# A graph layer with residual norm on one core: each accumulating matmul as two over half the rows, into two PSUM banks

## The chip, the cores and the metric

The kernel runs on one core of one Trainium2 chip. The metric is device time in microseconds (us), the median of the runs. The engines named below are TensorE (PE; its weight loads are listed apart as PEld), VectorE (DVE), ScalarE (ACT), GpSimd (POOL) and SyncE (SP), which issues nearly all the transfers.

## What is computed

`adj` is a 10000 x 10000 float32 matrix with few nonzero entries, treated as dense. `x` and `item` are 10000 x 128.

```
h   = item @ W_item.T + b_item            # 10000 x 128
b   = x @ W_user.T + b_user               # 10000 x 128
y   = x + relu(adj @ h + b)
out = (y - mean(y)) / sqrt(var(y) + 1e-5) # along the 128 features
```

The work is `adj @ h`: 10000 x 10000 x 128 multiply-adds on 400 MB of `adj`.

## The kernel before, in words

The matmuls of this product are issued in the rounded format fp32r. `adj` and `h` are each split into a high part (rounded to fp32r) and a low part (what is left), and a product is the sum of three: high x high, low `h` x high `adj`, high `h` x low `adj`.

Users are worked in 20 groups, 19 of 512 (WIDE) and a last one of 272 (NARROW). Items are worked in 20 tiles of 4 chunks of 128 items; the last tile has 2 full chunks, the 16 left-over items (packed with their low parts into one matmul, L319) and one chunk that is not items but the users' own `x` against `W_user`. One group accumulates the transposed result, 128 features x 512 users, in one PSUM bank, `acc[parity]`; groups alternate between two banks. In `tile_product` (L307 to L323) a full tile is 12 matmuls of 128 rows x 512 columns: for each of 4 chunks one with `h_hi` (L315) and one with `h_lo` (L316) on `adj_hi`, then 4 with `h_hi` on `adj_lo` (L321). Every matmul has its own 128x128 weights.

SP loads `adj`, 1 MB a tile, into a ring of 5 buffers (`load_adj`), a buffer being free once its low part is made. ScalarE rounds a tile into `adj_hi` (`split_hi`, L380) when the tile has landed and TensorE is done with the tile four back (PART_RING = 4). VectorE subtracts to make `adj_lo` (`split_lo`, L505). TensorE waits for `hi_made` and then for `lo_made`. So up to four tiles stand ready ahead of TensorE.

The epilogue of a group is done during the next one, at fixed tiles of each engine's order: relu with the user bias on ScalarE after tile 4's cast (L402), the add of `x` on VectorE at tile 5 (L518), four transposes on TensorE before tile 7's matmuls (`turn_back`, L331), statistics on VectorE at tiles 8 and 9, the deviation on ScalarE at 11, reciprocal and shift on VectorE at 12 and 13, the normalising on ScalarE at 15 (L415), the store by SP at tile 2 of the group after. After the last group these run one after the other.

In group 0 the projection of items into `h` (`project_items`, L299, into a ring of 4 PSUM buffers `h_ps`) stands between the tiles: four tiles ahead before the first product, then 16 more, each in front of a tile's product. VectorE adds the bias (L486), ScalarE and GpSimd split `h`. Groups 2 to 17 run in a hardware loop over pairs.

Of the kernel before, what the change touches and what calls it, by code (L numbers as in the profile page):

```python
# [22 lines left out]
ALU = mybir.AluOpType  # L23
ACT = mybir.ActivationFunctionType

P = 128
N_USER = 10000
N_ITEM = 10000
HID = 128
# [4 lines left out]
GROUPS = N_USER // WIDE + 1  # L34
# [5 lines left out]
PER_TILE = 4  # L40
TILES = (FULL + 2) // PER_TILE
LAST = TILES - 1
# [9 lines left out]
PART_RING = 4  # L52
ITEM_RING = 4
H_RING = 4
H_PS_RING = 4
LEAD = 4
WARM = 5


RELU_AT = 4  # L60
ADD_X_AT = 5
TURN_AT = 7
# [13 lines left out]
def width(g):  # L76

    return NARROW if isinstance(g, int) and g == GROUPS - 1 else WIDE
# [24 lines left out]
def chunk(t, c):  # L103

    if t < LAST:
        return t * PER_TILE + c
    return USER if c == AT_USER else t * PER_TILE + c - AT_FULL
# [12 lines left out]
def gnn_kernel(nc, adj_t, adj_tail, x_t, adj_narrow, tail_narrow, x_narrow, item_t, weights, out):  # L120
    with ExitStack() as ctx:  # L121
# [3 lines left out]
        def psum(name, shape):  # L125
            return ctx.enter_context(nc.psum_tensor(name, shape, F32))

        def sem(name):
            return ctx.enter_context(nc.semaphore(name))

        adj = sb("adj", [P, ADJ_RING, PER_TILE, WIDE])
        adj_hi = sb("adj_hi", [P, PART_RING, PER_TILE, WIDE], F32R)
        adj_lo = sb("adj_lo", [P, PART_RING, PER_TILE, WIDE], F32R)
        tail_in = sb("tail_in", [P, WIDE])
        tail_pack = sb("tail_pack", [P, WIDE], F32R)
        xg = sb("xg", [P, WIDE])
        h_hi = sb("h_hi", [P, USER + 1, HID], F32R)
        h_lo = sb("h_lo", [P, USER + 1, HID], F32R)
# [18 lines left out]
        bias_user = w_all[:, 2 * HID:2 * HID + 1]  # L157
        b_item = w_all[:, 2 * HID + 1:2 * HID + 2]

        acc = [psum(f"acc{i}", [P, 512]) for i in range(2)]  # L160
        z_ps = psum("z_ps", [P, BLOCKS, HID])
        h_ps = [psum(f"h_ps{i}", [P, PER_TILE, HID]) for i in range(H_PS_RING)]
        bias_ps = psum("bias_ps", [P, HID])

        adj_landed = [sem(f"adj_landed{i}") for i in range(ADJ_RING)]
        half_landed = sem("half_landed")
# [20 lines left out]
        hi_made = sem("hi_made")  # L187
        lo_made = sem("lo_made")
        tile_done = sem("tile_done")
        relu_done = sem("relu_done")  # L190
        z_added = sem("z_added")
        z_turned = sem("z_turned")
# [85 lines left out]
        @block.tensor  # L278
        def _(pe):
            def warm_up():  # L280

                pe.wait_ge(ident_ready, 1)
                for b in range(WARM):
                    nc.tensor.matmul(z_ps[:, b % BLOCKS, :], ident[:, :], ident[:, :], start=True, stop=True)

            def spread_bias():

                pe.wait_ge(weights_landed, 16)
                nc.tensor.matmul(bias_ps[:, :], b_item.to_broadcast([P, P]), ident[:, :],
                                 start=True, stop=True).then_inc(bias_spread, 1)  # L290

            def project_items(t):

                pe.wait_ge(item_landed[t % ITEM_RING], 16 * (t // ITEM_RING + 1))
                if t >= H_PS_RING:
                    pe.wait_ge(h_full_made, t - H_PS_RING + 1)
                n = full_chunks(t)
                for c in range(n):
                    mm = nc.tensor.matmul(h_ps[t % H_PS_RING][:, c, :], items[:, t % ITEM_RING, c * P:c * P + P],  # L299
                                          w_item, start=True, stop=True)  # L300
                if t == LAST:
                    pe.wait_ge(items_tail_landed, 16 * len(PACKS))
                    mm = nc.tensor.matmul(h_ps[t % H_PS_RING][:, n, :], items_tail, w_item,
                                          start=True, stop=True)
                mm.then_inc(h_product, 1)

            def tile_product(g, t, parity):  # L307
                s = t % PART_RING
                u = width(g)
                into = acc[parity][:, 0:u]  # L310
                for places, steps in parts(g, t):
                    pe.wait_ge(hi_made, steps)
                    for c in places:
                        k = chunk(t, c)
                        nc.tensor.matmul(into, h_hi[:, k, :], adj_hi[:, s, c, 0:u], start=(k == 0), stop=False)  # L315
                        nc.tensor.matmul(into, h_lo[:, k, :], adj_hi[:, s, c, 0:u], start=False, stop=False)  # L316
                    pe.wait_ge(lo_made, steps)
                    if t == LAST and AT_USER in places:
                        nc.tensor.matmul(into, h_pack[:, :], tail_pack[:, 0:u], start=False, stop=False)  # L319
                    for c in places:  # L320
                        mm = nc.tensor.matmul(into, h_hi[:, chunk(t, c), :], adj_lo[:, s, c, 0:u],  # L321
                                              start=False, stop=(t == LAST and c == PER_TILE - 1))
                mm.then_inc(tile_done, 1)  # L323

            def turn_back(g):

                pe.wait_ge(z_added, g + 1)
                if later(g, 1):
                    pe.wait_ge(out_ready, g)
                for b in range(blocks(g)):  # L330
                    mm = nc.tensor.transpose(z_ps[:, b, :], z_t[:, b * P:b * P + P], ident[:, :])  # L331
                mm.then_inc(z_turned, 1)

            def group(g, parity):
                if later(g, 2):
                    pe.wait_ge(relu_done, g - 1)
                for t in range(TILES):
                    if t == TURN_AT:
                        turn_back(g - 1)
                    tile_product(g, t, parity)  # L340

            warm_up()
            spread_bias()
            for t in range(LEAD):
                project_items(t)
            for t in range(TILES):
                if t >= 1 and t + LEAD - 1 < TILES:
                    project_items(t + LEAD - 1)
                if t == LAST:
                    pe.wait_ge(w_lo_made, 1)  # L350
                    pe.wait_ge(h_pack_made, 1)
                pe.wait_ge(h_lo_made, t + 1)
                tile_product(0, t, 0)
            pe.wait_ge(pads_ready, 1)
            group(1, 1)
            with pe.Fori(1, LOOP_PAIRS + 1) as i:
                group(2 * i, 0)
                group(2 * i + 1, 1)
            group(GROUPS - 2, 0)
            group(GROUPS - 1, 1)  # L360
            turn_back(GROUPS - 1)

        @block.scalar
        def _(act):
# [29 lines left out]
                nc.scalar.copy(h_hi[:, t * PER_TILE:t * PER_TILE + n, :],  # L394
                               h_full[:, t % H_RING, 0:n, :]).then_inc(h_hi_made, 1)

            def relu(g, parity):
                act.wait_ge(tile_done, (g + 1) * TILES)
                if later(g, 1):
                    act.wait_ge(z_turned, g)  # L400
                u = width(g)
                nc.scalar.activation(z_t[:, 0:u], acc[parity][:, 0:u], ACT.Relu,  # L402
                                     bias=bias_user).then_inc(relu_done, 1)

            def deviation(g):
                act.wait_ge(moments_done, g + 1)
# [12 lines left out]
            def group(g, parity):  # L419
                for t in range(TILES):  # L420
                    split_hi(g, t)
                    if t == RELU_AT:
                        relu(g - 1, 1 - parity)
                    if t == STD_AT:
                        deviation(g - 1)
                    if t == NORM_AT:
                        normalise(g - 1)
# [17 lines left out]
                group(2 * i + 1, 1)  # L445
            group(GROUPS - 2, 0)
            group(GROUPS - 1, 1)
            relu(GROUPS - 1, 1)
            deviation(GROUPS - 1)
            normalise(GROUPS - 1)  # L450

# [27 lines left out]
        def _(dve):  # L479
# [28 lines left out]
            def split_lo_half(half):  # L508
# [3 lines left out]
                nc.vector.tensor_tensor(adj_lo[:, 0, a:b, :], adj[:, 0, a:b, :],  # L512
                                        adj_hi[:, 0, a:b, :].bitcast(F32), ALU.subtract).then_inc(lo_made, 1)

            def add_x(g):
                dve.wait_ge(relu_done, g + 1)
                u = width(g)
                nc.vector.tensor_tensor(z_t[:, 0:u], z_t[:, 0:u], xg[:, 0:u], ALU.add).then_inc(z_added, 1)  # L518
# [22 lines left out]
                nc.vector.scalar_tensor_tensor(out=shift[:, :], in0=moments[:, :, 0], scalar=-1.0,  # L541
                                               in1=rstd[:, :], op0=ALU.mult, op1=ALU.mult).then_inc(shift_done, 1)

            def group(g):
                for t in range(TILES):
                    split_lo(g, t)
                    if t == ADD_X_AT:
                        add_x(g - 1)
                    if t == STATS_AT:
                        statistics(g - 1)  # L550
                    if t == MOMENTS_AT:
                        aggregate(g - 1)
                    if t == RSTD_AT:
                        reciprocal(g - 1)
                    if t == SHIFT_AT:
                        mean_shift(g - 1)
# [1 line left out]
            nc.vector.memset(tail_in[:, :], 0.0).then_inc(tail_in_zeroed, 1)  # L558
            nc.vector.memset(eps[:, :], EPS).then_inc(pads_ready, 1)
            dve.wait_ge(bias_spread, 1)  # L560
            nc.vector.tensor_copy(bias_item[:, :], bias_ps[:, :]).then_inc(bias_ready, 1)
            dve.wait_ge(bias_ready, 1)
            for t in range(LEAD):
                add_item_bias(t)
# [2 lines left out]
            for t in range(1, TILES):  # L567
                split_lo(0, t)
                if t + LEAD - 1 < TILES:
                    add_item_bias(t + LEAD - 1)  # L570
            group(1)
            with dve.Fori(1, LOOP_PAIRS + 1) as i:
                group(2 * i)
                group(2 * i + 1)
            group(GROUPS - 2)
            group(GROUPS - 1)
            add_x(GROUPS - 1)
            statistics(GROUPS - 1)
            aggregate(GROUPS - 1)
# [33 lines left out]
```

## Time and profile before

| | us |
|---|---|
| median of 3 runs | 1103.01 (1102.78 to 1103.82) |
| the profiled execution | 1102.25 |
| its span, first to last instruction | 1100.5 |
| busy: PE, PEld | 1089.7 (99%), 908.1 (83%) |
| busy: DVE, ACT, POOL | 944.2 (86%), 807.5 (73%), 57.8 (5%) |
| moved by DMA | 417.15 MB, mean 379 GB/s |

The profile shows one execution. A matmul's length runs from its start to the modelled end of its output, so matmuls in a row overlap, and their pitch, from start to start, is what they take of TensorE's time. The granted clock is that of TensorE as a share of 2.4 GHz. The idle time that a row shows in brackets stands ahead of the instruction, with the engine that ended it. Starts are in us from the start of the span.

### The profile page before, as it was taken

The page shows a single profiled execution, that of the slowest core. Times are in us where ns is not written, and L with a number is a line of the kernel's source. Part 1 is how long each engine was busy: PE and PEld are TensorE (multiplying, and loading weights), DVE is VectorE, ACT ScalarE, POOL GpSimd, SP SyncE. Part 2 cuts the span into 40 slices and gives each one's busy share as a digit, 9 for nine tenths or more (in the row PEclk, how much of TensorE's full clock was granted, in tenths as well). Part 3 has the DMA queues.
Part 4 walks back from the last instruction along what each step waited for, and adds up shares of the span by engine and source line. Part 5 has one row for each costly group of instructions (what it writes and reads, how often), then busy time and mean ns, then how long its engine had stood idle before and what let it go on. Part 6 is the DMA issues. An engine that isn't in the chain of part 4 may idle for free. (4 is left out here: it accounts for less than half of the span.)

```text
span 1100.5 us, 14565 instructions
## 1 busy us (share of the span) xinstructions
PE 1089.7 (99%) x5009; PEld 908.1 (83%) x5009; DVE 944.2 (86%) x682; ACT 807.5 (73%) x584; POOL 57.8 (5%) x29
## 2 busy tenths in 40 slices
PE   8999999999999999999999999999999999999997
PEld 7878888888888888888888888888888888888887
DVE  6889988888888888888888888888888888888876
ACT  5677877777777777777777777676767777777765
POOL 5870000000000000000000000000000000000000
PEclk9999999999999999999999999999999999999999
DMA  9999999999999999999999999999999999999996
GB/s 344 371 361 408 390 423 388 387 391 398 373 404 372 403 376 376 404 395 371 389 385 403 374 381 395 393 379 395 383 387 385 386 388 393 381 393 379 396 265 198
DMA packets 76324, 417.15 MB, mean 379 GB/s; under 512 B 8784, under 2 KB 19328, under 8 KB 30224
## 3 DMA queue, kind: packets, MB, share of 16 engines
q1 hardware_dynamic: 76160, 416.75, 97.8%
q8 instruction: 13, 0.21, 0.1%
q10 hardware_dynamic: 144, 0.13, 0.0%
q14 instruction: 7, 0.06, 0.0%
HBM read 411.67 MB, written 5.18 MB: 379 GB/s over the span
## 5 line engine op out<-in xcount | busy, mean ns | idle before, releaser
L505 DVE TENSOR_TENSOR adj_lo<-adj,adj_hi 128x2048 fp32r<-128x2048 f32 (+2 forms) x399 | 868.9, 2192 | 112.5 <-ACT adj_hi L380 110.0
L380 ACT CAST adj_hi<-adj 128x2048 fp32r<-128x2048 f32 (+2 forms) x399 | 731.1, 1833 | 261.7 <-PE acc L321 212.7
L315 PE MATMUL acc<-adj_hi,h_hi 128*128 128x512 f32 (+1 forms) x1580 | 608.2, 386 | 1.6 <-ACT adj_hi L386 1.6
L316 PE MATMUL acc<-adj_hi,h_lo 128*128 128x512 f32 (+1 forms) x1580 | 604.9, 384 | 0.0
L321 PE MATMUL acc<-adj_lo,h_hi 128*128 128x512 f32 (+1 forms) x1580 | 419.6, 385 | 0.8 <-DVE adj_lo L512 0.6
L315 PEld LDWEIGHTS acc<-adj_hi,h_hi 128*128 128x128 f32 x1580 | 296.8, 188 | 59.6 <-POOL h_lo L467 1.7
L316 PEld LDWEIGHTS acc<-adj_hi,h_lo 128*128 128x128 f32 x1580 | 296.9, 188 | 57.5
L321 PEld LDWEIGHTS acc<-adj_lo,h_hi 128*128 128x128 f32 x1580 | 292.5, 188 | 61.6 <-DVE adj_lo L505 2.3
L467 POOL TENSOR_TENSOR h_lo<-h_full,h_hi 128x512 fp32r<-128x512 f32 (+1 forms) x20 | 53.7, 2690 | 21.6 <-ACT h_hi L394 21.3
L523 DVE BATCH_NORM_STATS2 stats<-z_ps 128x6 f32<-128x128 f32 x79 | 17.6, 286 | 29.2 <-PE z_ps L331 29.2
L415 ACT ACTIVATE items<-z_ps,shift,rstd 128x128 f32<-128x128 f32 x79 | 29.7, 457 | 0.4 <-DVE shift L541 0.4
L375 ACT CAST tail_pack<-tail_in 128x512 fp32r<-128x512 f32 (+1 forms) x20 | 12.2, 610 | 14.9 <-PE acc L321 14.9
L299 PEld LDWEIGHTS h_ps<-w_all,items 128*128 128x128 f32 x156 | 21.5, 205 | 1.3
L299 PE MATMUL h_ps<-w_all,items 128*128 128x128 f32 x156 | 21.6, 288 | 0.0
L394 ACT CAST h_hi<-h_full 128x512 fp32r<-128x512 f32 (+1 forms) x20 | 12.0, 602 | 6.8 <-DVE h_full L486 6.8
L486 DVE TENSOR_TENSOR h_full<-h_ps,bias_item 128x512 f32<-128x512 f32 (+1 forms) x20 | 13.5, 677 | 2.6 <-PE h_ps L299 2.6
L402 ACT ACTIVATE items<-acc,w_all 128x512 f32<-128x512 f32 (+1 forms) x20 | 13.4, 672 | 2.6 <-PE acc L321 2.6
L518 DVE TENSOR_TENSOR items<-items,xg 128x512 f32<-128x512 f32 (+1 forms) x20 | 13.4, 672 | 1.4 <-ACT items L402 1.4
L498 DVE TENSOR_TENSOR tail_pack<-tail_in,tail_pack 16x512 fp32r<-16x512 f32 (+1 forms) x20 | 13.5, 676 | 0.6
L500 DVE TENSOR_TENSOR adj_lo<-xg,adj_hi 128x512 fp32r<-128x512 f32 (+1 forms) x20 | 13.8, 688 | 0.3
L331 PE MATMUL z_ps<-ident,items 128*128 128x128 f32 x79 | 11.9, 273 | 1.1 <-DVE items L518 1.1
L331 PEld LDWEIGHTS z_ps<-ident,items 128*128 128x128 f32 x79 | 9.7, 140 | 3.6 <-DVE items L518 1.3
(31 smaller groups left out, 63.4 us busy)
## 6 DMA issues: line engine op xcount, KB each, us to landing
adj<-adj_t SPq DMA_DIRECT2D x360, 1024.0 KB, 7.4
adj<-adj_t SPq DMA_DIRECT2D x21, 512.0 KB, 5.4
adj<-adj_narrow SPq DMA_DIRECT2D x19, 544.0 KB, 5.3
items<-item_t SPq DMA_DIRECT2D x19, 256.0 KB, 4.7
xg<-x_t SPq DMA_DIRECT2D x19, 256.0 KB, 4.5
out<-items SPq DMA_DIRECT2D x19, 256.0 KB, 7.4
tail_in<-adj_tail SPq DMA_DIRECT2D x57, 32.0 KB, 4.1
adj<-adj_narrow SPq DMA_DIRECT2D x1, 272.0 KB, 3.8
```

The costliest lines, as they stand in the source:

```text
L299: mm = nc.tensor.matmul(h_ps[t % H_PS_RING][:, c, :], items[:, t % ITEM_RING, c * P:c * P + P], w_item, start=True, stop=True)
L315: nc.tensor.matmul(into, h_hi[:, k, :], adj_hi[:, s, c, 0:u], start=(k == 0), stop=False)
L316: nc.tensor.matmul(into, h_lo[:, k, :], adj_hi[:, s, c, 0:u], start=False, stop=False)
L321: mm = nc.tensor.matmul(into, h_hi[:, chunk(t, c), :], adj_lo[:, s, c, 0:u], start=False, stop=(t == LAST and c == PER_TILE - 1))
L331: mm = nc.tensor.transpose(z_ps[:, b, :], z_t[:, b * P:b * P + P], ident[:, :])
L380: nc.scalar.copy(adj_hi[:, s, start:, 0:u], adj[:, a, start:, 0:u]).then_inc(hi_made, 1)
L415: ins = nc.scalar.activation(normed[:, b, :], z_ps[:, b, :], ACT.Identity, bias=shift[:, b:b + 1], scale=rstd[:, b:b + 1])
L467: nc.gpsimd.tensor_tensor(h_lo[:, k:k + n, :], h_full[:, t % H_RING, 0:n, :], h_hi[:, k:k + n, :].bitcast(F32), ALU.subtract).then_inc(h_l ...
L486: nc.vector.tensor_tensor(h_full[:, s, 0:n, :], h_ps[t % H_PS_RING][:, 0:n, :], bias_item[:, None, :].to_broadcast([P, n, HID]), ALU.add). ...
L500: nc.vector.tensor_tensor(adj_lo[:, s, AT_USER, 0:u], xg[:, 0:u], adj_hi[:, s, AT_USER, 0:u].bitcast(F32), ALU.subtract).then_inc(lo_made, 1)
L505: nc.vector.tensor_tensor(adj_lo[:, s, start:, 0:u], adj[:, a, start:, 0:u], adj_hi[:, s, start:, 0:u].bitcast(F32), ALU.subtract).then_in ...
L523: ins = nc.vector.bn_stats(stats[:, b, :], z_ps[:, b, :])
```

## The change

Each accumulating matmul becomes two, one over rows (partitions) 0 to 63 of weights and data and one over rows 64 to 127, into two PSUM banks. The order is: both halves with `h_hi`, both with `h_lo`, chunk by chunk, then both halves of each chunk with `adj_lo`. There are four accumulator banks in place of two. To make room in the eight banks, the ring `h_ps` has three buffers in place of four, and the item bias shares the bank `z_ps`. The epilogue adds the two halves: ScalarE copies the second half to SBUF (tile 2), VectorE adds the first half to it (tile 3), and the relu with bias then runs on the sum in SBUF (tile 4). An accumulator is free when the halves are summed.

```diff
-H_PS_RING = 4
+H_PS_RING = 3
+ROWS = ((0, P // 2), (P // 2, P))
...
+COPY_AT, SUM_AT = 2, 3
...
-        acc = [psum(f"acc{i}", [P, 512]) for i in range(2)]
+        acc = [[psum(f"acc{i}_{r}", [P, 512]) for r in range(2)] for i in range(2)]
...
-        bias_ps = psum("bias_ps", [P, HID])
...
-                nc.tensor.matmul(bias_ps[:, :], b_item.to_broadcast([P, P]), ident[:, :],
+                nc.tensor.matmul(z_ps[:, 0, :], b_item.to_broadcast([P, P]), ident[:, :],
...
-                into = acc[parity][:, 0:u]
...
-                        nc.tensor.matmul(into, h_hi[:, k, :], adj_hi[:, s, c, 0:u], start=(k == 0), stop=False)
-                        nc.tensor.matmul(into, h_lo[:, k, :], adj_hi[:, s, c, 0:u], start=False, stop=False)
+                        for r, (a, b) in enumerate(ROWS):
+                            nc.tensor.matmul(acc[parity][r][:, 0:u], h_hi[a:b, k, :], adj_hi[a:b, s, c, 0:u],
+                                             start=(k == 0), stop=False)
+                        for r, (a, b) in enumerate(ROWS):
+                            nc.tensor.matmul(acc[parity][r][:, 0:u], h_lo[a:b, k, :], adj_hi[a:b, s, c, 0:u],
+                                             start=False, stop=False)
...
-                        nc.tensor.matmul(into, h_pack[:, :], tail_pack[:, 0:u], start=False, stop=False)
+                        for r, (a, b) in enumerate(ROWS):
+                            nc.tensor.matmul(acc[parity][r][:, 0:u], h_pack[a:b, :], tail_pack[a:b, 0:u],
+                                             start=False, stop=False)
...
-                        mm = nc.tensor.matmul(into, h_hi[:, chunk(t, c), :], adj_lo[:, s, c, 0:u],
-                                              start=False, stop=(t == LAST and c == PER_TILE - 1))
+                        for r, (a, b) in enumerate(ROWS):
+                            mm = nc.tensor.matmul(acc[parity][r][:, 0:u], h_hi[a:b, chunk(t, c), :],
+                                                  adj_lo[a:b, s, c, 0:u],
+                                                  start=False, stop=(t == LAST and c == PER_TILE - 1))
...
-                    pe.wait_ge(relu_done, g - 1)
+                    pe.wait_ge(halves_summed, g - 1)
...
-            def relu(g, parity):
+            def copy_half(g, parity):
                 act.wait_ge(tile_done, (g + 1) * TILES)
                 if later(g, 1):
                     act.wait_ge(z_turned, g)
                 u = width(g)
-                nc.scalar.activation(z_t[:, 0:u], acc[parity][:, 0:u], ACT.Relu,
-                                     bias=bias_user).then_inc(relu_done, 1)
+                nc.scalar.copy(z_t[:, 0:u], acc[parity][1][:, 0:u]).then_inc(half_copied, 1)
+
+            def relu(g):
+                act.wait_ge(halves_summed, g + 1)
+                u = width(g)
+                nc.scalar.activation(z_t[:, 0:u], z_t[:, 0:u], ACT.Relu, bias=bias_user).then_inc(relu_done, 1)
...
+            def sum_halves(g, parity):
+                dve.wait_ge(half_copied, g + 1)
+                u = width(g)
+                nc.vector.tensor_tensor(z_t[:, 0:u], acc[parity][0][:, 0:u], z_t[:, 0:u],
+                                        ALU.add).then_inc(halves_summed, 1)
```

After the last group the copy and the sum stand ahead of the relu in the same way.

## Rows read from the trace of the kernel before

**Rows 1.** The page: busy time, then busy tenths and DMA by 40 slices.

```profile
PE 1089.7 (99%) x5009; PEld 908.1 (83%) x5009; DVE 944.2 (86%) x682; ACT 807.5 (73%) x584; POOL 57.8 (5%) x29
...
DMA  9999999999999999999999999999999999999996
GB/s 344 371 361 408 390 423 388 387 391 398 373 404 372 403 376 376 404 395 371 389 385 403 374 381 395 393 379 395 383 387 385 386 388 393 381 393 379 396 265 198
```

**Rows 2.** Windows: busy time of each engine in the middle of the run.

```profile
core 0: us, PE busy (x) PEld busy (x) DVE busy (x) ACT busy (x) POOL busy (x), PEclk, DMA share, GB/s
120.00:1030.00 910.00, 910.00 (x4048) 753.63 (x4048) 793.24 (x551) 679.21 (x470) 0.00 (x0) 1.00 0.99 388
```

**Rows 3.** Waits from 120 to 1030 us, the longest in total.

```profile
engine line waited for: us in total, times, longest us
ACT adj_hi L380 <- PE acc L321: 200.3, 278, 1.2
DVE adj_lo L505 <- ACT adj_hi L380: 86.6, 185, 0.9
DVE stats L523 <- PE z_ps L331: 27.6, 17, 1.6
ACT adj_hi L380 <- DMA adj<-adj_t: 15.6, 20, 1.3
```

**Rows 4.** Timeline of TensorE, a wide tile (start, length, what).

```profile
502.40 0.39 PE L315 MATMUL acc<-adj_hi,h_hi 128*128 128x512 f32 x1
502.41 0.19 PEld L316 LDWEIGHTS acc<-adj_hi,h_lo 128*128 128x128 f32 x1
...
502.63 0.39 PE L316 MATMUL acc<-adj_hi,h_lo 128*128 128x512 f32 x1
...
505.12 0.39 PE L315 MATMUL acc<-adj_hi,h_hi 128*128 128x512 f32 x1
```

**Rows 5.** Timeline of TensorE, the first matmul of two narrow tiles.

```profile
1065.53 0.29 PE L315 MATMUL acc<-adj_hi,h_hi 128*128 128x272 f32 x1
...
1067.03 0.28 PE L315 MATMUL acc<-adj_hi,h_hi 128*128 128x272 f32 x1
```

**Rows 6.** Groups by line and shape, TensorE (count, busy us, mean ns).

```profile
L315 PE MATMUL acc<-adj_hi,h_hi 128*128 128x512 f32 x1501 | 587.4, 391 | 1.6 <-ACT adj_hi L386 1.6
...
L315 PE MATMUL acc<-adj_hi,h_hi 128*128 128x272 f32 x79 | 20.8, 291 | 0.0
...
L319 PE MATMUL acc<-tail_pack,h_pack 128*128 128x512 f32 x19 | 7.5, 394 | 0.0
...
L319 PE MATMUL acc<-tail_pack,h_pack 128*128 128x272 f32 x1 | 0.3, 289 | 0.0
```

**Rows 7.** Timeline around the transposes of one group.

```profile
537.09 0.59 PEld L331 LDWEIGHTS z_ps<-ident,items 128*128 128x128 f32 x4
537.31 0.60 PE L331 MATMUL z_ps<-ident,items 128*128 128x128 f32 x4
...
537.64 0.19 PEld L315 LDWEIGHTS acc<-adj_hi,h_hi 128*128 128x128 f32 x1
537.67 0.47 PE L315 MATMUL acc<-adj_hi,h_hi 128*128 128x512 f32 x1
537.75 0.19 PEld L316 LDWEIGHTS acc<-adj_hi,h_lo 128*128 128x128 f32 x1
```

**Rows 8.** The page's groups: relu and add of the epilogue.

```profile
L402 ACT ACTIVATE items<-acc,w_all 128x512 f32<-128x512 f32 (+1 forms) x20 | 13.4, 672 | 2.6 <-PE acc L321 2.6
L518 DVE TENSOR_TENSOR items<-items,xg 128x512 f32<-128x512 f32 (+1 forms) x20 | 13.4, 672 | 1.4 <-ACT items L402 1.4
```

**Rows 9.** Timeline: a cast and a subtraction of a wide tile.

```profile
534.02 2.29 DVE L505 TENSOR_TENSOR adj_lo<-adj,adj_hi 128x2048 fp32r<-128x2048 f32 x1 [0.43 <-ACT adj_hi L380]
534.79 1.92 ACT L380 CAST adj_hi<-adj 128x2048 fp32r<-128x2048 f32 x1 [0.80 <-PE acc L321]
```

**Rows 10.** Timeline: after the last matmul.

```profile
1093.05 0.41 PE L321 MATMUL acc<-adj_lo,h_hi 128*128 128x272 f32 x2
1093.51 0.49 ACT L402 ACTIVATE items<-acc,w_all 128x272 f32<-128x272 f32 x1 [2.61 <-PE acc L321]
1094.03 0.44 DVE L518 TENSOR_TENSOR items<-items,xg 128x272 f32<-128x272 f32 x1 [1.44 <-ACT items L402]
```

**Rows 11.** Timeline: the first four projections.

```profile
5.03 5.19 PE L299 MATMUL h_ps<-w_all,items 128*128 128x128 f32 x32
...
7.06 0.69 DVE L486 TENSOR_TENSOR h_full<-h_ps,bias_item 128x512 f32<-128x512 f32 x1 [1.49 <-PE h_ps L299]
```

More of the change, by code:

```diff
@@ L189, in gnn_kernel @@
         tile_done = sem("tile_done")
+        half_copied = sem("half_copied")
+        halves_summed = sem("halves_summed")
         relu_done = sem("relu_done")
@@ L421, in group @@
                     split_hi(g, t)
+                    if t == COPY_AT:
+                        copy_half(g - 1, 1 - parity)
                     if t == RELU_AT:
-                        relu(g - 1, 1 - parity)
+                        relu(g - 1)
                     if t == STD_AT:
@@ L447, in _ @@
             group(GROUPS - 1, 1)
-            relu(GROUPS - 1, 1)
+            copy_half(GROUPS - 1, 1)
+            relu(GROUPS - 1)
             deviation(GROUPS - 1)
@@ L542, in mean_shift, with group @@
                                                in1=rstd[:, :], op0=ALU.mult, op1=ALU.mult).then_inc(shift_done, 1)
-            def group(g):
+            def group(g, parity):
                 for t in range(TILES):
                     split_lo(g, t)
+                    if t == SUM_AT:
+                        sum_halves(g - 1, 1 - parity)
                     if t == ADD_X_AT:
@@ L560, in _ @@
             dve.wait_ge(bias_spread, 1)
-            nc.vector.tensor_copy(bias_item[:, :], bias_ps[:, :]).then_inc(bias_ready, 1)
+            nc.vector.tensor_copy(bias_item[:, :], z_ps[:, 0, :]).then_inc(bias_ready, 1)
             dve.wait_ge(bias_ready, 1)
@@ L570, in _ @@
                     add_item_bias(t + LEAD - 1)
-            group(1)
+            group(1, 1)
             with dve.Fori(1, LOOP_PAIRS + 1) as i:
[L573 to L576, printed above, removed]
+                group(2 * i, 0)
+                group(2 * i + 1, 1)
+            group(GROUPS - 2, 0)
+            group(GROUPS - 1, 1)
+            sum_halves(GROUPS - 1, 1)
             add_x(GROUPS - 1)
```

## The prediction

> **What bounds the kernel now.** I read the busy shares first. TensorE is busy 99% of the span, VectorE 86%, ScalarE 73%, and the DMA line stands at 9 in nearly every slice [rows 1]. Two resources look full, so the middle of the run decides: from 120 to 1030 us TensorE is busy in all of the 910 us at a granted clock of 1.00 (the 2.4 GHz level), while DMA moves 388 GB/s [rows 2]. The waits tell the two apart. In that stretch ScalarE waits 200.3 us for TensorE to free a buffer of parts and only 15.6 us for a landing transfer, and no wait of TensorE stands in the list [rows 3]. So adj arrives early enough, the engines ahead of TensorE run into it, and the end is set by the pitch at which TensorE takes accumulating matmuls.
>
> That pitch comes from the timeline. One tile is 12 matmuls of 512 columns; the same place of two tiles in a row starts at 502.40 and 505.12, so 2.72 / 12 = 0.2267 us each [rows 4]. In the last group the matmuls have 272 columns and a tile takes 1067.03 - 1065.53 = 1.50 us, 0.1250 us each [rows 5]. The two give a price per column, (0.2267 - 0.1250) / 240 = 0.424 ns, and a fixed part per matmul of 0.2267 - 512 x 0.000424 = 0.0098 us. There are 3 x 1501 + 19 = 4522 wide and 3 x 79 + 1 = 238 narrow ones [rows 6]; 4522 x 0.2267 = 1025 us and 238 x 0.125 = 30 us are 1055 of the 1100.5 us.
>
> The weight load in front of each matmul is hidden now. It starts when the matmul before it starts (502.41 beside 502.40) [rows 4]. Its own length shows where the matmul is short: the four transposes have starts spread over 537.31 to 537.64, 0.110 us apart, and the load that follows them starts at 537.64, the next one at 537.75, again 0.11 later [rows 7]. So one load and the start behind it need 0.110 us, under 0.2267 and also under 0.125.
>
> **The change part by part.** *The matmuls.* Each of the 4760 becomes two over 64 rows with the same number of columns. The trace has no half-row matmul, so the pair is bounded from both sides. If the halves stream side by side in their own rows, the pair needs what one full one did, 0.2267 us wide; if they stream one after the other, twice that. I take side by side: the halves use different rows and different banks, and the trace shows two neighbouring matmuls in flight together already (0.39 us long at a pitch of 0.2267) [rows 4]. The Trainium skill says the same of halves ("TensorEngine Tiling (Array Packing)", Key Properties: different tiles can load and multiply in parallel); no run here shows it yet.
>
> *The weight loads.* There are two per pair, each of 64 rows and 128 columns. From below they cost no more than one load does (each half takes half the time, or both go at once), from above 2 x 0.110 = 0.220 us. I take the upper end, since all load rows of the trace show one load starting after one matmul start, in order [rows 4, 7]. In wide groups 0.220 still hides under 0.2267, with 0.0067 us to spare: cost 0. If that cover goes, each 0.001 us costs 4.5 us. In the narrow group it does not hide: 238 x (0.220 - 0.125) = 22.6 us.
> Here the Trainium skill speaks against the change: "TensorE: Matmul & The Clock Gate", LDWEIGHTS (loading the stationary operand), says that a load's time goes by its columns and not by its rows, at columns / 1.2 ns. By that, as an estimate, a pair of loads takes 213 ns and the narrow group loses 238 x (0.213 - 0.125) = 21 us. The trace agrees for full loads (110 ns); it has no half load.
>
> *Ends of stretches.* The second half lags its partner by one load, 0.11 us. That shows where the stream of accumulating matmuls stops: at the 16 projections in group 0 and the 20 turnings back, 36 x 0.11 = 4.0 us. Going from half rows to the full rows of these and back may also empty the array: at worst the 0.39 - 0.2267 = 0.163 us by which a matmul outlasts its pitch, at 72 changes, 11.8 us; at best nothing. Today the first accumulating matmul after the transposes shows 0.47 us in place of 0.39, and the first transpose shows no such excess [rows 4, 7]; I take half of this 0.08 at every change, 72 x 0.04 = 2.9 us. The Trainium skill ("TensorEngine Tiling (Array Packing)", Key Properties) says that changing the tiling mode drains TensorE; by that rule it would be the 11.8 us and the total some 9 us more.
>
> *The epilogue.* ScalarE gains a copy of 128x512 out of PSUM and VectorE a sum of the same size, 20 each, at about 0.67 us by today's relu and add [rows 8]; the relu moves from PSUM to SBUF. The copy waits for the last tile of the group ahead, the very count that the cast behind it (tile 3) waits for, so no new wait delays the casts; it makes them 0.67 us later. Queued behind the sum is the subtraction of tile 4; behind the relu, which now waits for the sum, the cast of tile 5, and TensorE waits for these. ScalarE idles 0.80 us of each tile waiting for TensorE and VectorE 0.43 us before its subtraction [rows 9], and the parts are made up to four tiles ahead, so both catch up within two tiles. Cost 0. Were both on the path it would be 20 x 1.34 = 27 us. After the last matmul nothing covers them: copy 0.49, sum 0.44 (as today's narrow relu and add) and two handoffs of 0.03 make +1.0 us [rows 10]. The wait before a reused accumulator moves from the relu to the sum, over a group earlier than needed: 0.
>
> *The projections.* With three PSUM buffers the fourth projection waits for the first bias add. That ends at 7.06 + 0.69 = 7.75 us, and the fourth eight of the 32 matmuls between 5.03 and 10.22 start after 9 us [rows 11]. Cost 0; the shared bank of the bias costs nothing either, as the turning back comes a group later.
>
> *The sum*, on the profiled execution's 1102.25 us: 0 (wide) + 22.6 (narrow) + 4.0 + 2.9 + 1.0 = +30.5, so 1132.8 us. The median of the runs is 0.76 us above the profiled execution: 1133.5, which I give as 1133.
>
> **The rivals.**
> *The fixed part is paid by each half, one after the other.* The 0.0098 us belongs to starting a matmul on new weights; if starts pass one at a time, a wide pair takes 0.2365 and the run gains 4522 x 0.0098 = 44 us more: 1178. For it: starts are in order in every row. Against: a start in one half could pass while the other half streams. Up to 1200 with the full drain and slightly longer loads.
> *Faster.* The loads of the halves don't stand in line (or take half as long), and each half makes its start while its partner streams, so that the fixed part goes. Then a wide pair takes 512 x 0.000424 = 0.2169 and a narrow one 0.1152: 1103.0 - 44.3 - 2.3 + 2.9 + 1.0 = 1060. Transfers could follow: 388 x 0.2267 / 0.2169 = 406 GB/s, and one slice shows 423 [rows 1, 2]. VectorE's subtraction of 2.29 us [rows 9] fits a tile of 12 x 0.2169 = 2.60 us. Against it: a half must still finish its own stream before its own next start. It decides as soon as loads are hidden and more than 3.9 / 4522 = 0.9 ns of the 9.8 goes.
> *Loads hidden, nothing gained.* As the forecast without its 22.6 and 4.0: 1107, or a little less without the drains.
> *The halves don't overlap*, so the change does not do what two row halves suggest: 1103 + 4522 x 0.2267 + 238 x 0.125 + 1 = 2159 us. Nothing in the trace excludes it, since every row is of full height.
>
> **How the numbers follow.** Forecast 0.41 (its own range, with the drain between its ends and loads at 0.108 to 0.115 us: 1120 to 1155), fixed part twice 0.16, faster 0.19, loads hidden 0.10, no overlap 0.14. A measurement of this kernel tells 0.2% from nothing, 1100.8 to 1105.2. Faster is the faster rival, 0.19; within is 0.06 out of the hidden loads; slower is the rest, 0.04 + 0.41 + 0.16 + 0.14 = 0.75. The range goes from 1058 (the faster rival's end) to 1200 (the fixed part twice, with its extras); it leaves out the no-overlap case and about 0.05 at its ends.
>
> **What would show it.** Right: in the timeline of a wide group two half matmuls per 0.227 us, the second 0.11 us behind the first, one load starting at each start; in the last group a pair every 0.22 us, about 2.6 us a tile, so that the group lasts some 23 us longer; TensorE still without waits in the middle, ScalarE still waiting for it. Wrong: a wide pair at 0.237 (fixed part twice), at 0.217 with both starts together (faster), a last group at the present 1.50 us a tile (loads hidden), starts 0.227 us apart (no overlap), or new waits of TensorE for parts after a group's third tile (epilogue not covered).

## The result, and the profile after

The changed kernel takes 1156.61 us (median of 4 runs, 1154.45 to 1158.86) beside 1103.32 us for the kernel before in the same rounds: 1.0484 times as long, 95% interval 1.0471 to 1.0496. Slower was forecast, 1133 us in a range of 1058 to 1200. The time is in the range in part by luck: of the steps behind the number one was 22.6 us too dear, and a cost of 41.0 us is missing.

The page after, its busy times, clock and transfers by slice, and the queue that loads instructions (packets, MB, share):

```profile
PE 1117.4 (97%) x9769; PEld 925.5 (80%) x9769; DVE 955.2 (83%) x702; ACT 817.8 (71%) x604; POOL 56.1 (5%) x29
...
PE   8999999989998999899989998999899999999997
...
GB/s 341 325 343 408 401 392 398 388 386 328 371 390 386 312 374 379 399 315 375 385 387 314 371 399 376 312 372 385 390 315 368 404 373 339 365 400 382 383 274 200
...
q8 instruction: 87, 1.43, 0.5%
```

TensorE has a slice below 9 at every fourth place, where it had none in the middle, and the transfers dip in the slice behind it. Something happens once in some 116 us, which is two groups. TensorE's slices and the same queue before:

```profile
PE   8999999999999999999999999999999999999997
...
q8 instruction: 13, 0.21, 0.1%
```

Away from those places the pairs go as the full matmuls did. Timeline after, the first matmuls of two wide tiles (one row holds both halves, x2; a length of 0.39 us for the two, that of one, means that they start together), two weight loads, and the first matmuls of two narrow tiles:

```profile
695.98 0.39 PE L318 MATMUL acc<-adj_hi,h_hi 64*128 64x512 f32 x2
696.21 0.39 PE L321 MATMUL acc<-adj_hi,h_lo 64*128 64x512 f32 x2
...
698.70 0.39 PE L318 MATMUL acc<-adj_hi,h_hi 64*128 64x512 f32 x2
```

```profile
316.87 0.39 PE L318 MATMUL acc<-adj_hi,h_hi 64*128 64x512 f32 x2
316.87 0.19 PEld L321 LDWEIGHTS acc<-adj_hi,h_lo 64*128 64x128 f32 x2
```

```profile
1121.22 0.29 PE L318 MATMUL acc<-adj_hi,h_hi 64*128 64x272 f32 x2
...
1122.72 0.29 PE L318 MATMUL acc<-adj_hi,h_hi 64*128 64x272 f32 x2
```

A wide tile takes 698.70 - 695.98 = 2.72 us and a narrow one 1.50, both as before [rows 4, 5]. Two loads end within 0.19 us, the length of one before [rows 4]: the halves load together, and both matmuls start together.

The place that recurs is the end of every second group. The timeline there, and the granted clock (the first of the three figures at the row's end) in the 10 us ahead and the 12 around it:

```profile
252.08 0.62 PE L330 MATMUL acc<-adj_lo,h_hi 64*128 64x512 f32 x4
...
252.42 2.29 DVE L522 TENSOR_TENSOR adj_lo<-adj,adj_hi 128x2048 fp32r<-128x2048 f32 x1 [0.43 <-ACT adj_hi L390]
252.81 0.58 ACT L412 COPY items<-acc 128x512 f32<-128x512 f32 x1 [0.42 <-PE acc L330]
253.29 1.90 ACT L390 CAST adj_hi<-adj 128x2048 fp32r<-128x2048 f32 x1
...
256.38 0.79 PE L318 MATMUL acc<-adj_hi,h_hi 64*128 64x512 f32 x2 [3.69 <-issue]
...
256.97 0.63 PE L321 MATMUL acc<-adj_hi,h_lo 64*128 64x512 f32 x2
...
257.39 0.63 PE L318 MATMUL acc<-adj_hi,h_hi 64*128 64x512 f32 x2
```

```profile
240.00:250.00 10.00, 10.00 (x90) 8.30 (x90) 8.55 (x7) 7.43 (x6) 0.00 (x0) 1.00 0.97 367
250.00:262.00 12.00, 8.31 (x60) 6.57 (x59) 7.18 (x4) 5.39 (x4) 0.00 (x0) 0.86 1.01 414
```

TensorE stands still for 3.69 us, and the wait is called "issue": the profile shows no buffer and no semaphore that ended it. (Of the seven gaps, four are called so; three are put down to a cast, on which e2 has more.) Then pairs go 0.42 to 0.43 us apart, at the 1.2 GHz level, until 259.53. There are seven such gaps, from the start of one pair to the start of the next 3.2 to 4.7 us, and TensorE's loop over groups 2 to 17 has eight turns, hence seven jumps back from the end of the loop's body to its start.

The spans differ by 1153.9 - 1100.5 = 53.4 us. The first transposes after each group divide it. Between them a group takes 54.43 us before and 54.78 after where there is no gap, and 59.4 to 61.2 where there is one:

| part | us |
|---|---|
| seven groups with a gap, above 54.78 each | 41.0 |
| up to the first transposes (107.32 against 101.89) | 5.4 |
| 18 intervals between transposes, 0.35 to 0.37 each | 6.3 |
| the last interval (22.15 against 21.47) | 0.7 |
| after the last transposes (5.94 both) | 0.0 |

The 0.35 us stands at the transposes, which before followed without a pause [rows 7]. Timeline after:

```profile
215.88 1.07 PE L330 MATMUL acc<-adj_lo,h_hi 64*128 64x512 f32 x8
...
216.88 0.42 PEld L341 LDWEIGHTS z_ps<-ident,items 128*128 128x128 f32 x4 [0.35 <-issue]
216.88 0.66 PE L341 MATMUL z_ps<-ident,items 128*128 128x128 f32 x4
...
217.47 0.19 PEld L318 LDWEIGHTS acc<-adj_hi,h_hi 64*128 64x128 f32 x2 [0.17 <-issue]
```

The first full-height load starts when the half-height matmuls are about to end (215.88 + 1.07). Before, it started with the last matmul ahead of it, at 537.09 [rows 7]; that matmul is the last of these four, 0.2267 us apart:

```profile
536.40 1.07 PE L321 MATMUL acc<-adj_lo,h_hi 128*128 128x512 f32 x4
```

### The profile page after: what moved, and what is told of

It reads as the page before. It is cut to its first block and busy times, and to the rows that moved or that the text cites. A ratio compares the mean times of both kernels' runs of the same rounds, so it can differ in the third digit from the quotient of the medians.

```text
span 1153.9 us, 24126 instructions
## 1 busy us (share of the span) xinstructions
PE 1117.4 (97%) x9769; PEld 925.5 (80%) x9769; DVE 955.2 (83%) x702; ACT 817.8 (71%) x604; POOL 56.1 (5%) x29
## 5 line engine op out<-in xcount | busy, mean ns | idle before, releaser
L318 PE MATMUL acc<-adj_hi,h_hi 64*128 64x512 f32 (+1 forms) x3160 | 620.5, 389 | 26.4 <-issue 15.4
L321 PE MATMUL acc<-adj_hi,h_lo 64*128 64x512 f32 (+1 forms) x3160 | 615.7, 386 | 0.0
L330 PE MATMUL acc<-adj_lo,h_hi 64*128 64x512 f32 (+1 forms) x3160 | 423.5, 384 | 0.9 <-DVE adj_lo L529 0.8
L318 PEld LDWEIGHTS acc<-adj_hi,h_hi 64*128 64x128 f32 x3160 | 303.9, 187 | 90.6 <-issue 20.5
L321 PEld LDWEIGHTS acc<-adj_hi,h_lo 64*128 64x128 f32 x3160 | 304.0, 187 | 56.0
L330 PEld LDWEIGHTS acc<-adj_lo,h_hi 64*128 64x128 f32 x3160 | 298.4, 186 | 58.9 <-DVE adj_lo L529 1.2
L417 ACT ACTIVATE items<-items,w_all 128x512 f32<-128x512 f32 (+1 forms) x20 | 14.2, 712 | 8.9 <-DVE items L535 8.9
L412 ACT COPY items<-acc 128x512 f32<-128x512 f32 (+1 forms) x20 | 11.5, 576 | 9.9 <-PE acc L330 9.9
L535 DVE TENSOR_TENSOR items<-acc,items 128x512 f32<-128x512 f32 (+1 forms) x20 | 13.4, 672 | 1.4 <-ACT items L412 1.4
```

The costliest lines, as they stand in the source:

```text
L318: nc.tensor.matmul(acc[parity][r][:, 0:u], h_hi[a:b, k, :], adj_hi[a:b, s, c, 0:u], start=(k == 0), stop=False)
L321: nc.tensor.matmul(acc[parity][r][:, 0:u], h_lo[a:b, k, :], adj_hi[a:b, s, c, 0:u], start=False, stop=False)
L330: mm = nc.tensor.matmul(acc[parity][r][:, 0:u], h_hi[a:b, chunk(t, c), :], adj_lo[a:b, s, c, 0:u], start=False, stop=(t == LAST and c == P ...
L417: nc.scalar.activation(z_t[:, 0:u], z_t[:, 0:u], ACT.Relu, bias=bias_user).then_inc(relu_done, 1)
```

## Experiments

**e1.** Are the gaps TensorE's loop or the work at a group's start?

```diff
-            with pe.Fori(1, LOOP_PAIRS + 1) as i:
+            for i in range(1, LOOP_PAIRS + 1):
                 group(2 * i, 0)
                 group(2 * i + 1, 1)
```

> The changed kernel with TensorE's loop over pairs of groups written out as 16 groups in a row; its instructions in their order, and all other engines, stay. Theory (the seven gaps of 3.3 to 4.7 us, and the slow clock after each, come at the jump back of TensorE's loop, whose body of 960 matmuls has to be fetched anew): the gaps go, what is left over the kernel before is 36 visits to full-height matmuls at 0.34 us and 0.9 us in the tail, 1103.3 + 12.2 + 0.9 = 1116. Rival (the gaps come from the work at a group's start: the copy and the sum, the accumulators, the casts that are late): they stay with the work, 1150 to 1160.

Measured 1115.23 us, 1.0105 (1.0088 to 1.0122) times before: the theory to within 1 us. Every wide group, from transposes to transposes, takes 54.78 us. At the end of group 3, where the gap was (L330 is the last of group 3, L318 behind it the first of group 4):

```profile
252.87 0.39 PE L321 MATMUL acc<-adj_hi,h_lo 64*128 64x512 f32 x2
253.10 0.62 PE L330 MATMUL acc<-adj_lo,h_hi 64*128 64x512 f32 x4
253.55 0.39 PE L318 MATMUL acc<-adj_hi,h_hi 64*128 64x512 f32 x2
253.78 0.39 PE L321 MATMUL acc<-adj_hi,h_lo 64*128 64x512 f32 x2
```

The new epilogue, in the same places, brings no gap. The instruction queue still moved 76 packets, so what costs is not that instructions are loaded but the jump.

**e2.** The same without any half matmul, in the kernel before.

```diff
-            with pe.Fori(1, LOOP_PAIRS + 1) as i:
-                group(2 * i, 0)
-                group(2 * i + 1, 1)
+            with pe.Fori(0, LOOP_PAIRS // 2) as i:
+                group(4 * i + 2, 0)
+                group(4 * i + 3, 1)
+                group(4 * i + 4, 0)
+                group(4 * i + 5, 1)
```

> The kernel before, TensorE's loop with four groups to a turn in place of two: 968 matmuls a turn, four turns, three jumps back; no matmul is halved. Theory (long loop body): gaps at the three jumps, 3 x 5.9 us on top, 1121. Rival (the gaps belong to half-row matmuls or to the new epilogue): 1103, no gap.

Measured 1114.81 us, 1.0108 (1.0091 to 1.0125) times before. Three gaps at the three jumps, none elsewhere in the loop, with 47 packets of instructions in place of 13. At 11.6 / 3 = 3.9 us a jump they are cheaper than the 5.9 expected. The second one in the timeline:

```profile
576.54 0.61 PE L321 MATMUL acc<-adj_lo,h_hi 128*128 128x512 f32 x2
579.39 0.79 PE L315 MATMUL acc<-adj_hi,h_hi 128*128 128x512 f32 x1 [2.24 <-ACT adj_hi L382]
579.98 0.63 PE L316 MATMUL acc<-adj_hi,h_lo 128*128 128x512 f32 x1
```

The wait is put down to a cast, but the cast that ends there makes a tile three further on, and e7 (below) has the same casts and no gap. After the first jump the clock stayed up and the group lost 2.4 us; after the other two it fell to 1.2 GHz and they lost 4.0 and 4.1. So of a jump's price here some 1.6 us is the clock.

**e7**, the control for both: the kernel before with TensorE's loop written out, as in e1.

> The kernel before with TensorE's loop written out as 16 groups in a row, a control: its loop of 484 matmuls a turn showed no gap, so 1101 to 1105 by either theory. Below that, writing the loop out would be a gain of its own and would have to be taken off the one of the changed kernel.

Measured 1104.28 us in one run, beside 1103.82 for the kernel before: no gain and no gap.

**e8.** Is the price per jump? The loop of e2 in the changed kernel.

> The changed kernel with four groups to a turn of TensorE's loop in place of two, so three jumps back in place of seven, with twice the matmuls a turn. Theory (the price is per jump, 41 us over seven): 1115 + 3 x 5.9 = 1133. Rival (the price goes by the instructions fetched, or by groups): 1150 to 1160 as with two groups.

Measured 1131.75 us, 1.0248 (1.0231 to 1.0265) times before. Three gaps and three groups of 60.6 to 61.7 us, the first gap here:

```profile
361.96 0.61 PE L330 MATMUL acc<-adj_lo,h_hi 64*128 64x512 f32 x4
366.45 0.79 PE L318 MATMUL acc<-adj_hi,h_hi 64*128 64x512 f32 x2 [3.88 <-issue]
```

By the medians a jump costs (1131.75 - 1115.23) / 3 = 5.5 us here and (1156.61 - 1115.23) / 7 = 5.9 us in the changed kernel; the profiled execution, the longest of the four here, has 6.4. So the price goes by jumps, for bodies of 960 and of 1920 matmuls alike. It does not go by what is loaded: the instruction queue moved 83 packets, nearly the 87 of the changed kernel.

The packets' own times say more. Each of the 13 gaps (seven after, three in e2, three here) has one packet of instructions, 16 KB, and the next matmul starts 2.6 to 2.75 us after that packet does, in every one. The queue between 252 and 257 us in the changed kernel, where the packet runs from 253.69 to 254.69 and the matmul starts at 256.38:

```profile
q8 instruction: 1, 0.02, 1.2%
```

With halves the packet starts 0.5 to 2.0 us after the last matmul's start, with full matmuls (e2) 0.1 to 0.2 us before it.

**e3.** What is the 0.35 us at the transposes? The adj_hi matmuls get their full height back; the adj_lo ones stay halves.

```diff
-                        for r, (a, b) in enumerate(ROWS):
-                            nc.tensor.matmul(acc[parity][r][:, 0:u], h_hi[a:b, k, :], adj_hi[a:b, s, c, 0:u],
...
+                        nc.tensor.matmul(acc[parity][0][:, 0:u], h_hi[:, k, :], adj_hi[:, s, c, 0:u], start=(k == 0), stop=False)
+                        nc.tensor.matmul(acc[parity][0][:, 0:u], h_lo[:, k, :], adj_hi[:, s, c, 0:u], start=False, stop=False)
```

> The changed kernel with only the adj_lo matmuls as two halves; those with adj_hi are of full height again, so TensorE goes from full to half height and back once a tile, 21 times a group. Theory (each change of height empties the array, 0.17 us): 20 x 21 x 0.34 = 143 us on top of 1103, 1246, up to 1290 if a loop body of 638 matmuls brings gaps too. Rival (the 0.34 us at each turning back belongs to the step between fp32r and f32 or to the transposes): 1104 to 1110.

Measured 1287.36 us in one run. The upper end came without the reason given for it: there is no gap at the jumps (17 packets; the body has 2 x 322 = 644 matmuls in the trace, not 638), and a visit costs more than 0.34. A group takes 63.8 us, (63.8 - 54.4) / 21 = 0.45 a visit. Both changes in the timeline:

```profile
501.03 0.39 PE L318 MATMUL acc<-adj_hi,h_lo 128*128 128x512 f32 x1
...
501.34 0.76 PEld L326 LDWEIGHTS acc<-adj_lo,h_hi 64*128 64x128 f32 x8 [0.36 <-issue]
501.35 1.19 PE L326 MATMUL acc<-adj_lo,h_hi 64*128 64x512 f32 x8
...
502.46 0.19 PEld L317 LDWEIGHTS acc<-adj_hi,h_hi 128*128 128x128 f32 x1 [0.36 <-issue]
502.47 0.50 PE L317 MATMUL acc<-adj_hi,h_hi 128*128 128x512 f32 x1
```

The matmul of the other height waits until the one ahead is about done (501.03 + 0.39 against 501.34) and then pays its weight load in the open (the first full matmul behind the halves is 0.50 us long in place of 0.39); all are fp32r here, so neither the format nor the transposes are the cause. That a change of height drains TensorE is what the Trainium skill states ("TensorEngine Tiling (Array Packing)", Key Properties); the trace agrees, with 0.31 us from the last start to the next load in place of 0.

**e4.** Does a half matmul cost as much as a full one?

```diff
-                        nc.tensor.matmul(into, h_hi[:, k, :], adj_hi[:, s, c, 0:u], start=(k == 0), stop=False)
+                        nc.tensor.matmul(into, h_hi[0:64, k, :], adj_hi[0:64, s, c, 0:u], start=(k == 0), stop=False)
...
```

> The kernel before with every accumulating matmul over rows 0 to 63 alone; the other half of the sum is left out. Theory (one half-height matmul takes TensorE as long as a full one, and two side by side cost nothing more): pitch 0.2267 us, 1103 + 12 for the changes of height = 1115, no gaps, the loop body being as long as before. Rival (half the rows take less time, and the pair of the changed kernel is two in a row): pitch toward the 0.11 us of a weight load, and the end set by VectorE's subtractions and the transfers, 950 to 1060.

Measured 2065.93 us in one run, neither. The theory on the pitch holds where the clock is up; then the clock falls and stays down:

```profile
11.15 0.39 PE L316 MATMUL acc<-adj_hi,h_lo 64*128 64x512 f32 x1
11.38 0.39 PE L315 MATMUL acc<-adj_hi,h_hi 64*128 64x512 f32 x1
11.62 0.38 PE L316 MATMUL acc<-adj_hi,h_lo 64*128 64x512 f32 x1
13.02 1.14 PE L321 MATMUL acc<-adj_lo,h_hi 64*128 64x512 f32 x2 [1.01 <-DVE adj_lo L512]
13.96 0.62 PE L315 MATMUL acc<-adj_hi,h_hi 64*128 64x512 f32 x1
14.39 0.62 PE L316 MATMUL acc<-adj_hi,h_lo 64*128 64x512 f32 x1
```

```profile
14.00:2050.00 2036.00, 2036.00 (x4929) 1560.63 (x4928) 941.74 (x665) 796.97 (x573) 47.63 (x20) 0.50 0.57 203
```

Half-height matmuls one by one start 0.23 us apart at first, as full ones do. The clock fell at 13.1 us, after a wait of 1.01 us for a subtraction. From 14 us on it is 0.50 (the first of the three figures at the end of the window's row) although TensorE is busy in all of the 2036 us, and the pitch is 0.43. Full-height matmuls had the same fall at the start in e7, 0.50 from 12.9 us, but were back at 1.00 from 16.3 us on. So the half matmul is not the cheaper one, and the pair at 0.2267 is two side by side.

**e5.** Do the halves overlap for their rows or for their banks?

```diff
-ROWS = ((0, P // 2), (P // 2, P))
+ROWS = ((0, P // 2), (0, P // 2))
```

> The changed kernel with both halves of each matmul on rows 0 to 63, still into two banks; rows 64 to 127 are left out and the first half is counted twice. Theory (the two run side by side because they use different rows): they follow one another, and since half-height matmuls alone went at the 1.2 GHz level, 0.4267 us each in the run with one half, 4522 x 2 x 0.4267 + 238 x 2 x 0.227 + some 60 us = 4030. Rival (two banks, or two accumulations in turn, are what lets them overlap): a pair still takes 0.2267, 1150 to 1160.

Measured 4048.49 us in one run, as the theory says. A row holds a pair, one matmul behind the other:

```profile
1000.38 1.05 PE L318 MATMUL acc<-adj_hi,h_hi 64*128 64x512 f32 x2
1001.23 1.05 PE L321 MATMUL acc<-adj_hi,h_lo 64*128 64x512 f32 x2
```

0.85 us a pair is two in a row at the low clock. Two banks alone give no overlap; different rows do.

**e6.** Does the order of the halves matter?

```diff
+                    for r, (a, b) in enumerate(ROWS):
+                        into = acc[parity][r][:, 0:u]
                         for c in places:
                             k = chunk(t, c)
...
+                            nc.tensor.matmul(into, h_hi[a:b, k, :], adj_hi[a:b, s, c, 0:u], start=(k == 0), stop=False)
...
```

> The changed kernel with the order turned: of each tile first all matmuls over the lower rows, then all over the upper rows, in place of lower and upper in turn. The sums are the same. Theory (matmuls start in order, so two overlap only where neighbours use different rows): a tile takes 22 starts in a row in place of 12, at the 1.2 GHz level 22 x 0.4267 us, some 3680 in all (2000 if the clock stays at 2.4 GHz). Rival (each half of the array takes its own matmuls as they come, whatever stands between): 1150 to 1160.

Measured 2049.27 us in one run, granted clock 0.758 over the span. The order matters, so the rival falls. That the time is near the theory's 2000 is chance, since the clock didn't stay up and the order isn't strict. In a stretch at the full clock:

```profile
1000.63 0.39 PE L320 MATMUL acc<-adj_hi,h_lo 64*128 64x512 f32 x1
1000.86 0.39 PE L326 MATMUL acc<-adj_lo,h_hi 64*128 64x512 f32 x1
1000.87 0.49 PE L319 MATMUL acc<-adj_hi,h_hi 64*128 64x512 f32 x1
1001.09 0.39 PE L326 MATMUL acc<-adj_lo,h_hi 64*128 64x512 f32 x1
1001.20 0.39 PE L320 MATMUL acc<-adj_hi,h_lo 64*128 64x512 f32 x1
...
1002.83 0.49 PE L319 MATMUL acc<-adj_hi,h_hi 64*128 64x512 f32 x1
```

The other half's first matmul (1000.87) stands behind all four adj_lo matmuls (L326) of this half in the program and starts beside the first of them. It has passed the other three. So the four of one half overlap four of the other: half a tile takes 1002.83 - 1000.87 = 1.96 us, some 8.6 pitches of 0.2267, where strict order would take 11.

No version here beats the kernel before. A pair at best takes what one full matmul took, so with the gaps gone (e1) the change still costs 12 us, nearly all of it its changes of height.

## Why the prediction was right, and where it wasn't

*What bounds the kernel*, TensorE's pitch: right. e5 and e6 lengthen that pitch and the time goes with it.

*Halves side by side, a wide pair at 0.2267*: right (2.72 us a tile; e4 and e5 show that it is overlap, by rows). So the rivals "fixed part twice" (0.237 a pair), "faster" (0.217) and "no overlap" fall.

*Weight loads in line, 22.6 us in the narrow group*: wrong, and the largest term of the sum. A narrow tile at the present 1.50 us was the prediction's own sign for another case, "loads hidden, nothing gained" (0.10, 1107 us), and that case, with the drains at their full size, is what e1 measures without the gaps. The step took the upper bound because every row showed one load after one start. Those were loads into the same rows; loads into different rows go together, and the narrow tile kept its 1.50 us. By the Trainium skill's rule ("TensorE: Matmul & The Clock Gate", LDWEIGHTS) a load's time goes by its columns; the trace agrees, a half load being 0.19 us long like a full one, but two halves at once cost one.

*Ends of stretches, 4.0 + 2.9 us*: mis-sized. It measured 11.7 (5.4 to the first transposes, 6.3 after), close to the full drain of 11.8 that stood as the upper end, with no lag of the second half (4.0) since both start together. (At nearly all of the 16 projections, from the last accumulating matmul ahead of one to the first behind it is 1.40 us after and 1.04 before.) I halved a number with no row to support the halving; e3 shows that every change of height drains.

*The epilogue hidden, +1.0 us at the end*: right; e1 shows no wait from it, and the last interval gained 0.7.

*What is missing* is the largest term, 41.0 us: the changed kernel without its seven jumps is 41 us faster (e1), the kernel before with a body as long gets such gaps (e2), and the price goes by jumps (e8). Bodies of 484 matmuls (before) and 644 (e3) go round without a packet of instructions, from 234 to 1021 us and from 258 to 1173 us; those of 960, 968 and 1920 are loaded anew on each turn. Of the 41.0 us, the standing still is 25.8 (seven gaps of 27.35 us from start to start, less seven pitches); the 15.2 left are the slow clock behind. The prediction counted the doubled matmuls on TensorE's array and not in its program. The page before had the line to ask: 13 packets of instructions for a program that ran eight turns. Without gaps the step-by-step sum, less the loads, would have read 1103 + 7.9 = 1111; e1 is 1115. The forecast of 1133 is nearer to 1156.61 than that, because the 22.6 us that did not come stand in for part of the 41.0 that were not counted.

Shown is that the jump back of a long body costs it. That the stall is the reload of the first instructions is read from the packets, one in each of the 13 gaps and always the same 2.6 to 2.75 us ahead of the next matmul (e8); no run varied it by itself. A jump costs 3.9 us with full matmuls and some 6 with halves in part because the packet starts later with halves, and because the clock stayed up behind one of the three jumps in e2; why the packet starts later stays open.

## What to carry to other kernels

Halving matmuls over rows gives two that run side by side, loads included, so it frees nothing where one full matmul already fills the rows; it adds a drain at each change of height. A change that multiplies instructions should be counted in the loop body too: look at the instruction queue's packets, and at slices that dip once a turn. A jump's gap can also cost a slow clock behind it, here 15.2 of 41.0 us.

## What the runs showed of the hardware that I had not expected

Half-height matmuls alone left the clock at the 1.2 GHz level for 2036 us of unbroken work (e4), while pairs keep it at 1.00 (e1: 0.998 over the span). At the low level the pitch is 0.4267 us for 512 columns and 0.2267 us for 272 (e4), 0.833 ns a column with no fixed part left, where 0.0098 us was found at the full clock. A matmul on the other rows started ahead of three that stand before it in the program (e6). And what a jump back waits for shows in the instruction queue: a packet, and 2.6 to 2.75 us after its start the next matmul (after, e2, e8).
